# Keys of an attention unit loaded by one transfer that reads its source three times, in place of three transfers

## What was changed

One transfer per unit of keys, whose destination is the 72 rows and whose source has a leading dimension of 3 with step zero, ahead of the 24 rows. TensorE's wait is for one transfer (16) in place of three (48).

```diff
             def load_keys(n, g):
 
-                for a in range(PARTS):
-                    sp.dma_start(k_set[HD * PARTS * a:HD * PARTS * (a + 1), g, n].rearrange("p j t -> p (j t)"),
-                                 qk_scr[1, n, g].rearrange("d p j t -> (d p) (j t)")).then_inc(keys_loaded[n][g], 16)
+                src = qk_scr[1, n, g].rearrange("d p j t -> (d p) (j t)")
+                sp.dma_start(k_set[0:STACK, g, n].rearrange("p j t -> p (j t)"),
+                             src.unsqueeze(0).to_broadcast([PARTS, HD * PARTS, HG * TH])).then_inc(keys_loaded[n][g], 16)
...
                     for n in range(h + 1):
                         if (n, g) != (0, 0):
-                            pe.wait_ge(keys_loaded[n][g], 16 * PARTS)
+                            pe.wait_ge(keys_loaded[n][g], 16)
                     pe.wait_ge(queries_loaded[u], 16 * PARTS)
```

## The program it belongs to

```python
q = q * cos + rotate_half(q) * sin
k = k * cos + rotate_half(k) * sin
scores = jnp.einsum('bhqd,bhkd->bhqk', q, k) / jnp.sqrt(jnp.asarray(hd, x.dtype))
causal = jnp.tril(jnp.ones((T, T), dtype=bool))
scores = jnp.where(causal, scores, jnp.asarray(-jnp.inf, x.dtype))
attn = jax.nn.softmax(scores, axis=-1)
out = jnp.einsum('bhqk,bhkd->bhqd', attn, v)
out = out.transpose(0, 2, 1, 3).reshape(B, T, D)
return jnp.einsum('btd,ed->bte', out, Wo) + bo
```

## The kernel as it stood

| | |
|---|---|
| time, median of 3 runs | 225.18 us (225.1 to 225.2) |
| profiled execution | 224.55 us |
| its span, slowest core (all 8 cores) | 222.8 us (220.6 to 222.8) |
| PE, DVE, ACT, POOL busy | 92%, 75%, 67%, 36% |
| DMA packets and bytes | 9973, 14.01 MB |
| issues of k<-qk_parts, of q<-qk_parts | 21 and 21, 96.0 KB each |

### Profiler output for the unedited kernel

The page is one execution under the profiler, slowest core; times in us unless marked ns, Lnnn a source line. Parts: engine busy times, 40 slices in busy tenths (PEclk is TensorE's granted clock), DMA queues, the critical chain, the costliest instruction groups (busy, mean ns, idle before and its releaser), DMA issues.

```text
span 222.8 us, 5306 instructions; the slowest of 8 cores (220.6 to 222.8 us)
## 1 busy us (share of the span) xinstructions
PE 205.5 (92%) x1802; PEld 122.4 (55%) x1824; DVE 167.6 (75%) x595; ACT 149.9 (67%) x357; POOL 79.7 (36%) x191
## 2 busy tenths in 40 slices
PE   6888899889989999999999999999999998898985
PEld 2457867746745444335443443454546565596773
DVE  5986695399799699998799688978651388856941
ACT  6687497448655766585597578858799843515961
POOL 4773571066694235105401411133154332025010
PEclk9999999999999999999999999999999999879999
DMA  4879999101453132030131000010000000000000
GB/s 105 256 238 232 181 179 180 30 0 51 128 190 103 44 97 57 8 102 3 54 117 46 1 6 0 8 52 4 1 4 4 3 0 0 3 0 3 3 0 24
DMA packets 9973, 14.01 MB, mean 63 GB/s; under 512 B 2153, under 2 KB 7914, under 8 KB 9690
## 3 DMA queue, kind: packets, MB, share of 16 engines
q1 hardware_dynamic: 9946, 13.68, 24.0%
HBM read 8.20 MB, written 1.70 MB: 44 GB/s over the span
## 4 chain that ended last, share of the span: by engine, by line
PE 39%; issue 8%; DVE 4%; POOL 4%; ACT 2%; POOLq 0%; DVEq 0%; ACTq 0%
PE psum L1253 26%; PE psum L1657 11%; DVE parts_cmp L770 2%; ACT shared L1190 1%; POOL rstd L589 1%; POOL shared L689 1%; PE psum L1674 1%; POOL shared L621 1%; POOL base L627 0%; DVE stats L986 0%; POOL parts_cmp L689 0%; DVE rope_c L964 0%; POOL base L628 0%; DVE xa L980 0%; PE psum L1267 0%
## 5 line engine op out<-in xcount | busy, mean ns | idle before, releaser
L947 DVE CUSTOM_DVE_ANT_0 hidden<-psum,diagmask 128x128 bf16<-128x128 f32 (+7 forms) x128 | 89.2, 754 | 14.2 <-PE psum L1253 8.8
L1190 ACT ACTIVATE shared<-psum 128x512 f32<-128x512 f32 x108 | 57.9, 614 | 8.3 <-PE psum L1253 6.6
L1253 PE MATMUL psum<-k,q 128*128 128x512 bf16 (+3 forms) x185 | 47.2, 325 | 2.0 <-issue 1.0
L1253 PE MATMUL psum<-q,k 128*128 128x512 bf16 (+3 forms) x182 | 44.8, 325 | 0.5 <-DMA q<-shift 0.3
L1253 PEld LDWEIGHTS psum<-q,k 128*128 128x128 bf16 x192 | 16.7, 97 | 21.9 <-ACT shared L1190 7.3
L1657 PE MATMUL psum<-shared,v 128*32 128x256 f32 (+1 forms) x480 | 28.4, 362 | 0.2 <-ACT rope_c L1213 0.2
L1253 PEld LDWEIGHTS psum<-k,q 128*128 128x128 bf16 x192 | 15.6, 97 | 18.5 <-DVE mx L947 7.1
L689 POOL TENSOR_SCALAR_AFFINE_SELECT shared<-shared 128x512 f32<-128x512 f32 x24 | 15.0, 638 | 29.3 <-ACT shared L1190 21.9
L1253 PE MATMUL psum<-ones 128*128 128x512 bf16 x75 | 21.4, 403 | 2.2 <-DVE ones L889 2.1
L1190 ACT ACTIVATE parts_cmp<-psum 128x512 f32<-128x512 f32 x36 | 19.7, 604 | 0.2
L1657 PEld LDWEIGHTS psum<-shared,v 128*32 128x32 f32 x480 | 13.2, 109 | 11.1 <-issue 3.5
(11 more groups left out here) (240 smaller groups left out, 362.5 us busy)
## 6 DMA issues: line engine op xcount, KB each, us to landing
k<-qk_parts SPq DMA_DIRECT2D x21, 96.0 KB
q<-qk_parts SPq DMA_DIRECT2D x21, 96.0 KB
q<-q_rest SPq DMA_DIRECT2D x1, 1792.0 KB
k<-k_rest SPq DMA_DIRECT2D x1, 1792.0 KB
qk_parts<-parts_cmp SPq DMA_DIRECT2D x12, 128.0 KB, 2.3
masks<-in_masks SPq DMA_DIRECT2D x1, 1024.0 KB, 8.5
rope_c<-in_rope SPq DMA_DIRECT2D x1, 1024.0 KB, 11.2
xa<-in_x SPq DMA_DIRECT2D x2, 256.0 KB, 3.6
```

Source lines behind the costliest of these rows:

```text
L947: V.tensor_tensor_reduce(out=junk_v[:, x % 3, 0:n], in0=psum[:, first_bank:first_bank + (n + 511) // 512].rearrange("p a c -> p (a c)")[:, ...
L1190: A.activation(kept(e)[:, n * m:n * m + n, 0:512 // n], bank(BANK_OF["st", e, m][0]).rearrange("p (j q) -> p j q", j=n), ACT.Exp, scale=SC ...
L1253: return M.matmul(out, w, m, start=start, stop=stop)
```

## Forecast, written ahead of the run

TensorE was taken to bound the attention, 92% busy. It would go on after the shift at 79 to 80 us in place of 74.2, so 225.2 + 5.3 = 230.5 us, range 227.2 to 234.5.

## Timing with the edit

Slower: a run takes 3.7% more time than it did.

The kernel now takes 232.85 us (median of 6 runs, 232.28 to 235.92) against 225.14 us of the kernel before (6 runs beside it, 223.32 to 225.67): 7.7 us more. The ratio is 1.037, 95% interval 1.033 to 1.041 (the two medians alone give 1.034). One of the six, 235.92 us, is over 1.5% above the fastest, counts as a slow run and is left out of the ratio. The profiled execution took 232.28 us, its slowest core (6) 230.5 us.

A forecast was written before the change was run, and what follows sets the result against it.

The forecast's parts named there:

- The number of engines: Key loads: a common divisor of the outermost dimensions, 72 against 3, gives 3 engines with 24 rows of 4 KB each.
- Issue time: SyncE's key loads: one transfer takes about 0.7 us in place of 1.19, worth 0.3 us at best at the shift wait.
- The time of one row: 4 KB key row on one engine: estimated 0.2 to 0.27 us, so 24 rows take 5 to 6.5 us.
- The whole path: Second key load: issued at about 70 us, ends at 76 to 78, queries add 2 us; TensorE goes on at 79 to 80.
- The step that failed: First key load, at 59.5 us: delays the stores behind it, and so the second load by 1 to 2 us.
- The second wait: TensorE's wait for the shift behind the second load and queries: goes on at 79 to 80 us in place of 74.2.
- Slack of the later loads: Key loads after the second: they have 10 us or more of slack, mostly.

## Looking back

### Why the prediction was right in direction and main mechanism, and which of its steps failed

The main cause: with the repeated dimension of 3 outermost, each key load runs on 3 DMA engines in place of 12. Undisturbed it takes 3.8 us of transfer and lands about 6 us after its issue in place of 2.5; the first one was still at work 9 us after its issue. The two loads that TensorE needs soon (issued at 60 and 68 us in the kernel before) come too late. On the core that lost most TensorE waits 4.43 us for the first and 2.71 us for a small transfer behind the second, and its clock is at the lower level for a while after each. The kernel takes 7.7 us more: 225.14 to 232.85 us. It is shown from three sides: with the repeated dimension put second, so that 12 engines serve the same single transfer of 288 KB, the kernel took 224.75 us against 224.59 before; with three separate transfers, no repeat, but 3 engines each, 231.82 against 224.59 us; with the new form for the five later loads only, 225.25 against 225.19 us.

- **The number of engines** was worked out, before the change was seen to run, from the count of small packets, taking one completion for each engine that a transfer uses. The counts held: 3 for the new load (30 small packets, 27 of them of the small transfer of maxima, the shift), 12 with the repeat inside (39), 3 for each of three transfers with an outermost 3 (63 with two shifts). The share of busy engines bears this out, 0.19, which is 3 of 16, where only the new load runs. The Trainium skill, "DMA: Bandwidth & Descriptors", section "Why a DMA increments its semaphore by 16 and not by 1", states this rule: the engines are the largest number up to 16 that divides the outermost dimension (of more than one element) of both sides. The traces agree with it in all of these counts.
- **Issue time**: forecast 0.7 us in place of 1.19, worth 0.3 us at best. It measured 0.71, and 0.8 with the repeat inside, where nothing was gained (ratio 0.999). That SyncE issued without a gap was no limit worth removing.
- **The time of one row** on an engine was estimated at 0.2 to 0.27 us, from 232 to 256 GB/s in slices in which the engines were said to be nearly full. The page has them 7 to 9 tenths busy there, with other transfers than this one. Alone, 24 rows took 3.8 us, 0.16 us each. The transfer was shorter than forecast, but it began 2.0 us after its issue, where 1 us was allowed. The whole path, from the second load's issue to TensorE going on, was forecast at 9 to 10 us and measured 9.35 us (72.82 to 82.17): its terms were off both ways and balance, which is luck.
- **The step that failed: the first load was taken to delay only the stores behind it, and the second load by 1 to 2 us.** TensorE itself waits for it. The first tile that needs loaded keys came at about 66 us in the kernel before, and the loads issued at 60 and 61 us left little slack: one core already waited 1.2 us there. In the changed kernel this wait is 2.2 to 4.4 us by core. With the first load alone in the new form the kernel took 228.79 us, 4.2 us more. Its delay of the second load was larger too, 4.9 us (67.96 to 72.82 us on the same core), and it doesn't come by the stores. SyncE issues in one fixed order, and ahead of the second load stands a transfer of maxima; SyncE waits 5.0 us for ScalarE to write them, ScalarE waits for TensorE, and TensorE waits for the first load. ScalarE wrote them at 71.65 us in place of 66.78, 4.9 us later as well.
- **The term that was missing: TensorE's clock.** On core 6 the granted clock stood at the lower level, 1.2 GHz, for some microseconds after each wait (0.51 on average at 68 to 75 us), and the same eight matmuls took 1.92 us in place of 1.06. Its longer path is 6.9 us of waiting and 3.4 us that are nearly all matmuls at the lower clock. Not every wait has this price: on core 2 a second wait of 3.19 us was followed by matmuls at full speed.
- **The second wait**, for the shift queued behind the second load, was forecast as the whole loss, and it is there: 2.7 us on core 6, where TensorE went on at 82.2 us and 79 to 80 was forecast. With the second load alone in the new form it is 3.35 us, and that kernel took 230.5 us. That this is the forecast time to the digit is chance: the forecast had a loss of 5.3 us of waiting and none by the clock, and on that kernel's slowest core it is 3.0 us more of waiting (3.35 in place of 0.33) and 2.6 us by the clock.
- **Slack of the later loads**: forecast as "mostly" 10 us or more. It wasn't measured, but it was enough: with the five later loads alone in the new form the kernel took 225.25 us, against 225.19.

The measured 232.85 us lies inside the range that was given (227.2 to 234.5). The forecast of 230.5 us was 2.35 us too low: it had one wait where there are two, and no clock, and the one wait that it had was put at 5.3 us where it is 2.7. The two loads don't add: 4.2 and 5.9 us alone, 7.7 together. The two traces go that way: with both, TensorE comes to the second wait some 6 us late (79.46 in place of 73.39 us on core 6), but the second load is late with it, so that the wait is still 2.7 us in place of 3.35; and less time is lost to the clock after it (1.2 against 2.6 us in the profiled cores). Why the clock comes back sooner in the one than in the other wasn't tried, nor how much of the loss would stay with the clock held up by more fillers.

### What to carry to other kernels

Write a repeated or small dimension of a transfer anywhere but outermost: here an outermost 3 cost 3.1% in three transfers and 3.7% in one, and the same one transfer with the 3 second cost nothing. The rows then come in another order, and whatever they are paired with has to follow; here the queries didn't, so that kernel shows the time and isn't a finished replacement. Count a transfer's small packets to see on how many engines it runs, and price it by its landing, not its issue; then ask for each such load who needs it first, and what is queued behind it on the same engines: five of the seven were free, and the first two cost everything. Ask also what one engine's wait holds up in a queue with a fixed order: here TensorE's wait for the first load made the second one late. When a new wait of some microseconds falls on TensorE in a dense stretch, allow for the matmuls after it at half the clock as well: that was up to 3.4 us on top of 6.9 us of waiting here, and nothing after some of the waits.

### What the runs showed of the hardware that was not expected

- A transfer of 72 rows starts later after its issue than the ones of 24 of the kernel before: in the changed kernel nothing moves until 117.5 us for an issue at 115.48 (2.0 us), with the repeat inside until about 108.0 us for 106.54 (1.5 us), and in the kernel before data moves about 1 us after the issue of the first of three (106.15 us). The number of rows isn't all of it: with three transfers of 24 rows on 3 engines each, nothing moves until 114.5 us for an issue at 113.13 (1.4 us). Merging the three had this price at the start even on 12 engines; here it was hidden.
- An engine was not faster because few were busy. Three engines alone moved 4 KB rows at 26 GB/s each (78 GB/s at a share of 0.19). The same load on 12 engines moved 240 GB/s at a share of 0.61 (108.6 to 109.3 us), 25 GB/s for each busy engine. The 256 GB/s of the kernel before's page, at a share of 8 tenths, are of other transfers at the start of the kernel.
- In the kernel with the second load alone, the clock fell while TensorE was idle (0.72 at 76 to 77 us, in a wait that lasted from 74.0 to 77.4), and was back to 1.00 in the stretch from 84 us.
- The length of a wait doesn't tell alone whether the clock falls. In the changed kernel core 1 waited 2.2 us for the first load, and its three filler matmuls took 1.49 us after it; core 2 waited 3.19 us at the shift, and its fillers took 0.81 us, as at full clock:

```profile
81.62 0.39 PE L1253 MATMUL psum<-q,k 128*128 128x512 bf16 x1 [3.19 <-DMA q<-shift]
81.84 0.81 PE L1253 MATMUL psum<-ones 128*128 128x512 bf16 x3
```
